# Transposes of the second attention layer moved from TensorE and ScalarE to DMA from SBUF to SBUF

### Which function is being tuned?

```python
x = x + attn_a(layernorm(x))          # first attention layer
x = x + ffn(layernorm(x))
x = x + attn_b(layernorm(x))          # second attention layer: the one changed
x = x + ffn(layernorm(x))             # the same weights again

def attn_b(x):                        # x: [2048, 1024] per core, 16 heads of 64
    q, k, v = heads(x @ Wq.T + bq), heads(x @ Wk.T + bk), heads(x @ Wv.T + bv)
    qf, kf = phi(q), phi(k)           # exp(u - |x|^2/2)/sqrt(128) + 1e-6, 128 features a head
    # in 16 chunks of 128 positions, S and z summed over the chunks before:
    #   out = (qf @ S + (qf @ kf.T * mask) @ v) / (qf @ z + rowsum(qf @ kf.T * mask) + 1e-6)
    #   S += kf.T @ v ;  z += sum(kf)
    return out @ Wo.T + bo
```

### What does the change do?

All three turns of the second attention layer become `dma_start_transpose` from SBUF to SBUF on SyncE's queue. The identity matmuls (`b_transposes`, `key_transposes`, `ob_transposes`) and the copies out of PSUM (`x_evac`, `kf_evac`, `o_evac`) are gone. `kfT` is laid out by chunk, so that one turn reads 1024 columns in a row. A store's wait for its own landing becomes a separate step, `stored`, and SyncE's list is written in the order in which the transfers are used. Waits for PSUM banks that the identity matmuls had used go over to the work that used the bank before them.

```diff
         e.dma_start_transpose(out=hqT[:, 1024 * j:1024 * j + 1024].rearrange("p (a t) -> p a t", t=128),
                               in_=hqb[:, 1024 * j:1024 * j + 1024]).then_inc(S["d_ht%d" % j], 16)
 
+    def b_turn(e, t):
+        e.wait_ge(S["a_bln"], t + 1)
+        if t >= 2:
+            e.wait_ge(S["p_bv"], 4 * (t // 2))
+        e.dma_start_transpose(
+            out=xnT[:].rearrange("p (a q) -> p a q", q=256)[:, :, 128 * (t % 2):128 * (t % 2) + 128],
+            in_=g["xln"][:, 1024 * (t % 2):1024 * (t % 2) + 1024]).then_inc(S["d_bx%d" % (t % 2)], 16)
+
+    def kf_turn(e, c):
+        if c % 2 == 0:
+            e.wait_ge(S["v_f"], 2 * c + 4)
+        if c:
+            e.wait_ge(S["p_kv"], 3 * c)
+        for r in range(2):
+            e.dma_start_transpose(
+                out=kf[:, 1024 * r:1024 * r + 1024].rearrange("p (h t) -> p h t", t=128),
+                in_=kfT[:, 2048 * (c % 2) + 1024 * r:2048 * (c % 2) + 1024 * r + 1024]).then_inc(S["d_kf%d" % r], 16)
+
+    def o_turn(e, c):
+        e.wait_ge(S["v_nd"], 3 * c + 3)
+        if c:
+            e.wait_ge(S["p_bo"], 2 * c)
+        e.dma_start_transpose(out=obT[:].rearrange("p (a t) -> p a t", t=128), in_=ob[:]).then_inc(S["d_ob"], 16)
+
     def ffn_stream(e, f, src, dst):
         for n in range(17):
             if n:
...
             if f == 0 and n < 14:
                 e.wait_ge(S["d_xs%d" % (n - 12)], 64)
                 e.dma_start(out=xs(n), in_=r2v[:, n - 12, :]).then_inc(S["d_bi%d" % (n - 12)], 16)
+            if f == 0 and n == 14:
+                b_turn(e, 0)
+                b_turn(e, 1)
             if f == 0 and n == 13:
                 e.wait_ge(S["v_hq"], 64)
                 for o, i in ((g["mask"][:], "c_mask_ec"), (bqk[:, 0:8], "bq_col"), (bqk[:, 8:16], "bk_col"),
...
         def store(c):
             e.wait_ge(S["v_bo"], 2 * c + 2)
             e.dma_start(out=r3v[:, c, :], in_=resid(c)).then_inc(S["d_bs%d" % (c % 2)], 16)
+
+        def stored(c):
             e.wait_ge(S["d_bs%d" % (c % 2)], 16 * (c // 2 + 1))
 
         load_norm(2)
...
             e.wait_ge(S["d_xs%d" % q], 64)
         load_resid(0)
         load_resid(1)
+        b_turn(e, 2)
+        b_turn(e, 3)
         for gg in range(8):
+            c = 2 * gg
             if gg < 6:
-                load_norm(2 * gg + 4)
+                load_norm(c + 4)
+                load_norm(c + 5)
+            kf_turn(e, c)
             if gg:
-                store(2 * gg - 1)
-                load_resid(2 * gg + 1)
-            if gg < 6:
-                load_norm(2 * gg + 5)
+                store(c - 1)
+            if gg < 7:
+                kf_turn(e, c + 1)
+            if gg:
+                stored(c - 1)
+                load_resid(c + 1)
             if gg == 6:
                 e.wait_ge(S["a_bln"], 16)
                 load_resid(14)
                 e.dma_start(out=xs(0), in_=r3v[:, 0, :]).then_inc(S["d_xl0"], 16)
+            o_turn(e, c)
             if gg == 7:
                 x_turn(e, 16)
-            store(2 * gg)
+            o_turn(e, c + 1)
+            store(c)
             if gg < 6:
-                load_resid(2 * gg + 2)
+                b_turn(e, c + 4)
+                b_turn(e, c + 5)
+                stored(c)
+                load_resid(c + 2)
             if gg == 6:
                 e.wait_ge(S["p_qk"], 64)
                 for j in range(4):
                     load_bias(e, 1, j)
                 e.wait_ge(S["p_uf"], 120)
                 e.dma_start(out=b2r[:], in_=dr["b2_rep"]).then_inc(S["d_fc"], 16)
+        stored(14)
         e.dma_start(out=xs(1), in_=r3v[:, 1, :]).then_inc(S["d_xl1"], 16)
         store(15)
+        stored(15)
         for n in (2, 3):
             e.dma_start(out=xs(n), in_=r3v[:, n, :]).then_inc(S["d_xl%d" % n], 16)
 
...
             if not first:
                 if (n - 1) % 16 > 0:
                     e.wait_ge(S["v_m2"], n - 1)
-                for k in range(3):
+                for k in range(4):
                     output_block(n - 1, k)
-                if last and f == 0:
-                    e.wait_ge(S["v_res"], 32)
-                    b_transposes(e, 0)
-                    b_transposes(e, 1)
-                output_block(n - 1, 3)
 
     def attn_b_tensor(e):
 
         def qk(gq, b):
             c = 2 * gq - 2
             if b == 0:
-                e.wait_ge(S["a_bxt"], 2 * gq + 2)
+                e.wait_ge(S["d_bx0"], 16 * gq + 16)
+                e.wait_ge(S["d_bx1"], 16 * gq + 16)
             if gq == 0:
                 if b >= 3:
                     e.wait_ge(S["a_qk"], b - 2)
...
                     e.wait_ge(S["v_bo"], 2 * c - 1 + half)
                 elif c % 2 == 0:
                     e.wait_ge(S["v_kv"], 3 * c + 4 + half)
-                elif c < 13:
-                    e.wait_ge(S["a_bxt"], c + 5 - half)
                 else:
                     e.wait_ge(S["v_vc"], 2 * c + 5 + half)
                 for ic in range(NIC):
                     m = e.matmul(yb32[1 - half], obT[:, 128 * ic:128 * ic + 128], proj_rhs(3, ic, half),
                                  start=(ic == 0), stop=(ic == NIC - 1))
                 m.then_inc(S["p_bo"], 1)
-
-        def key_transposes(c):
-            ci = c % 2
-            for r in range(2):
-                if c == 0:
-                    e.wait_ge(S["a_bxt"], 3 + r)
-                elif ci == 0:
-                    e.wait_ge(S["v_bo"], 2 * c - r)
-                else:
-                    e.wait_ge(S["v_kv"], 3 * c - 1 - r)
-                for i in range(8):
-                    o = 256 * (8 * r + i) + 128 * ci
-                    m = e.transpose(yb16[r][:, 128 * i:128 * i + 128], kfT[:, o:o + 128], ident[:])
-                m.then_inc(S["p_kt"], 1)
 
         def scores(c, q):
             ci, gg = c % 2, c // 2
...
                 m.then_inc(S["p_nd"], 1)
 
         def states(c):
-            e.wait_ge(S["a_kf"], 2 * c + 2)
+            e.wait_ge(S["d_kf0"], 16 * c + 16)
+            e.wait_ge(S["d_kf1"], 16 * c + 16)
             e.wait_ge(S["v_am"], 4 * c + 4)
+            if c == 0:
+                e.wait_ge(S["v_vc"], 4)
+            elif c % 2:
+                e.wait_ge(S["v_kv"], 3 * c)
+            else:
+                e.wait_ge(S["v_bo"], 2 * c)
             for j, (h0, h1) in enumerate(NDH):
                 for h in range(h0, h1):
                     m = e.matmul(kvb(j)[:, 65 * (h - h0):65 * (h - h0) + 65],
                                  kf[:, 128 * h:128 * h + 128], v65(c)[:, 65 * h:65 * h + 65], start=True, stop=True)
                 m.then_inc(S["p_kv"], 1)
-
-        def ob_transposes(c):
-            gg = c // 2
-            e.wait_ge(S["v_nd"], 3 * c + 3)
-            if c % 2:
-                e.wait_ge(S["a_ot"], c)
-            elif gg < 7:
-                e.wait_ge(S["a_qk"], 8 * gg + 13)
-            else:
-                e.wait_ge(S["v_am"], 4 * c + 6)
-            for i in range(8):
-                m = e.transpose(obt_bank[:, 128 * i:128 * i + 128], ob[:, 128 * i:128 * i + 128], ident[:])
-            m.then_inc(S["p_ot"], 1)
 
         e.wait_ge(S["d_bw"], 512)
         e.wait_ge(S["v_bc"], 1)
...
                 numerators(c + 1)
                 if gg < 7:
                     states(c + 1)
-                ob_transposes(c)
                 if gg < 7:
                     qk(gg + 1, 6)
                     qk(gg + 1, 7)
                 output(c)
-                ob_transposes(c + 1)
             if gg < 7:
                 features(gg + 1, 0)
                 features(gg + 1, 1)
...
                 features(gg + 1, 3)
                 values(c + 3)
                 features(gg + 1, 4)
-                if gg < 6:
-                    e.wait_ge(S["v_vc"], 2 * c + 8)
-                    b_transposes(e, c + 4)
-                    e.wait_ge(S["v_vc"], 2 * c + 7)
-                    b_transposes(e, c + 5)
                 for j in range(5, 8):
                     features(gg + 1, j)
             if gg >= 0:
...
 
         def features(gq, j):
             for p in (0, 1):
-                fT = qfT if j < 4 else kfT
                 q = j % 4
+                if j < 4:
+                    o = qfT[:, 1024 * q:1024 * q + 1024].rearrange("p (k h t) -> p k h t", h=2, t=256)[:, :, p, :]
+                    u = pb[PAIR[j % 3][p]][:].rearrange("p (k t) -> p k t", t=256)
+                else:
+                    o = kfT[:].rearrange("p (c h t) -> p h c t", c=2, t=128)[:, 4 * q + p:4 * q + p + 3:2, :, :]
+                    u = pb[PAIR[j % 3][p]][:].rearrange("p (k c t) -> p k c t", c=2, t=128)
                 e.wait_ge(S["p_uf"], 16 * gq + 2 * j + 2)
-                e.activation(fT[:, 1024 * q:1024 * q + 1024].rearrange("p (k h t) -> p k h t", h=2, t=256)[:, :, p, :],
-                             pb[PAIR[j % 3][p]][:].rearrange("p (k t) -> p k t", t=256), Act.Exp,
-                             bias=cst[:, 5:6], scale=1.0).then_inc(S["a_uf"], 1)
-
-        def kf_evac(c):
```

(64 more changed lines are left out.)

### What does the profiler show before the change?

How to read it: one execution, slowest core, us unless ns; L and a number is a source line. 1 busy time by engine, 2 the same in 40 slices (tenths; PEclk the granted TensorE clock), 3 DMA queues, 4 the chain that set the end, 5 groups by cost and what they waited for, 6 DMA issues and landing times.

```text
span 1759.7 us, 28995 instructions; the slowest of 8 cores (1738.7 to 1759.7 us)
## 1 busy us (share of the span) xinstructions
PE 1551.2 (88%) x9764; PEld 856.3 (49%) x9764; DVE 1190.0 (68%) x2119; ACT 1009.2 (57%) x1360; POOL 244.7 (14%) x272
## 2 busy tenths in 40 slices
PE   3387787866899999999987999999879999999998
PEld 2255555544344444444445666666534444444443
DVE  3276778878777777777733555555768777777872
ACT  4287786866555556555535666666535555546551
POOL 1000000000122121221100111111111121111210
PEclk9698998868899999999998999999989999999997
DMA  9997566655335565463241212121323424334232
GB/s 173 250 295 241 182 192 215 192 166 173 81 78 123 109 122 114 102 126 79 48 133 50 73 73 73 73 73 69 107 70 75 108 58 105 70 93 95 68 61 72
DMA packets 227106, 205.09 MB, mean 117 GB/s; under 512 B 174976, under 2 KB 175232, under 8 KB 226960
## 3 DMA queue, kind: packets, MB, share of 16 engines
q1 hardware_dynamic: 214736, 174.39, 36.1%
q0 software_dynamic: 12224, 28.84, 8.0%
HBM read 147.09 MB, written 31.46 MB: 101 GB/s over the span
## 4 chain that ended last, share of the span: by engine, by line
PE 62%; DVE 15%; DMA 8%; issue 7%; ACT 5%; SPq 1%; POOL 1%; DVEq 1%; ACTq 0%; POOLq 0%
PE pb L651 21%; PE pb L664 21%; PE pb L709 5%; DMA xt<-x 2%; PE pbf L750 2%; DMA warena<-wr_t 2%; PE pbf L768 2%; PE pb L750 2%; PE pb L575 2%; DVE sa L1288 1%; DMA r_hbm<-xt 1%; PE pb L768 1%; PE pb L734 1%; PE pbf L575 1%; DMA w<-w_t 1%
## 5 line engine op out<-in xcount | busy, mean ns | idle before, releaser
L651 PE MATMUL pb<-w,xqT 128*128 128x512 fp8e4 x2048 | 452.1, 382 | 15.1 <-DVE hbuf L1448 12.7
L664 PE MATMUL pb<-w,hqT 128*128 128x512 fp8e4 x2048 | 456.2, 384 | 3.7 <-DVE xt L1433 3.7
L651 PEld LDWEIGHTS pb<-w,xqT 128*128 128x128 bf16 x2048 | 199.3, 98 | 265.6 <-issue 33.5
L664 PEld LDWEIGHTS pb<-w,hqT 128*128 128x128 bf16 x2048 | 202.5, 99 | 252.1 <-issue 27.0
L1043 ACT ACTIVATE hbuf<-hbuf 128x1024 f32<-128x1024 f32 x128 | 135.1, 1056 | 289.9 <-DVE hbuf L1448 286.0
L1037 ACT ACTIVATE hq<-hq,cst 128x1024 bf16<-128x1024 f16 x128 | 136.5, 1137 | 64.9 <-DVE hq L1481 64.9
L1048 ACT ACTIVATE sqjunk<-hbuf 128x1024 fp8e4<-128x1024 f32 x128 | 135.3, 1057 | 12.0 <-ACT hbuf L1043 0.4
L1448 DVE SCALAR_TENSOR_TENSOR hbuf<-pb,warena 128x512 f32<-128x512 f32 x128 | 93.8, 747 | 53.4 <-PE pb L651 50.5
L1448 DVE SCALAR_TENSOR_TENSOR hbuf<-pb,fx,b1r 128x512 f32<-128x512 f32 x128 | 93.8, 747 | 49.2 <-PE pb L651 46.3
L709 PE MATMUL pb<-xnT,warena 128*128 128x256 bf16 x1024 | 119.3, 276 | 4.2 <-ACT kT L1089 3.9
L709 PEld LDWEIGHTS pb<-xnT,warena 128*128 128x128 bf16 x1024 | 99.8, 99 | 17.4 <-issue 4.6
(11 more groups left out here) (238 smaller groups left out, 2312.2 us busy)
## 6 DMA issues: line engine op xcount, KB each, us to landing
w<-w_t SPq DMA_DIRECT2D x32, 1024.0 KB, 16.9
xt<-r_hbm SPq DMA_DIRECT2D x53, 512.0 KB, 4.2
w<-w_t SPq DMA_DIRECT2D x30, 512.0 KB, 9.0
stage<-w_t SPq DMA_DIRECT2D x28, 512.0 KB, 7.5
r_hbm<-xt SPq DMA_DIRECT2D x25, 512.0 KB, 3.0
y<-xt SPq DMA_DIRECT2D x16, 512.0 KB, 3.3
r_hbm<-xt POOLq DMA_DIRECT2D x8, 512.0 KB, 7.7
xt<-x POOLq DMA_DIRECT2D x8, 512.0 KB, 10.4
```

The source lines that it names most:

```text
L651: m = e.matmul(pb[cb % 4][:], xqT[n % 2][:, 128 * ic:128 * ic + 128], W8[:, 4096 * cb + 512 * ic:4096 * cb + 512 * ic + 512], start=(ic == ...
L664: m = e.matmul(pb[4 + oh][:], hqT[:, 128 * hc:128 * hc + 128], W8[:, o:o + 512], start=(hc == 0), stop=(hc == 31))
```

### How fast was the old version?

| | before |
|---|---|
| timed runs | 1854.69, 1751.76 and 1844.79 us (median 1844.79) |
| profiled execution | 1760.77 us |
| its span, slowest core (core 4) | 1759.7 us |
| spans of the eight cores | 1738.7 to 1759.7 us |
| TensorE matmul busy | 1551.2 us (88%) |
| VectorE busy | 1190.0 us (68%) |
| ScalarE busy | 1009.2 us (57%) |
| chain that ended last | TensorE 62%, VectorE 15%, DMA 8%, ScalarE 5% |

### What did the forecast say?

The prediction took nearly gapless TensorE to bound the second attention layer. Removed transposes 28 us, plus gaps 7, less latency 7, made 28 us off the 1844.79 us median: 1816 us, range 1712 to 1838.

### What happened to the run time?

New time over old: 0.9826, so faster.

| | before | after |
|---|---|---|
| timed runs, us | 1749.4, 1751.76, 1844.79, 1854.69 | 1718.71, 1719.36, 1720.37, 1720.38 |
| profiled execution, us | 1760.77 | 1720.38 |
| span, slowest core, us | 1759.7 | 1719.3 |
| TensorE busy, us | 1551.2 | 1510.5 |
| ScalarE busy, us | 1009.2 | 952.0 |

The ratio is 0.9826, with a 95% interval of 0.9814 to 0.9838: 30.4 us off 1749.4 us.

The account below looks back on a forecast made before the run.

Parts of the forecast that it names:

- The base of the sum: Time of the kernel before from which the gain was taken: the median of the timed runs, 1844.79 us, giving 1816 us.
- 28 us of transposes on TensorE, at their busy time: Second attention layer: 62 batches of eight transposes leave TensorE, at 0.45 us each, shortening the stage by 28 us.
- 7 us of gaps that go: TensorE's waits ahead of the input's transposes and for ScalarE's copies: 1 us saved in each of seven groups.
- 7 us of latency that shows: DMA turns exposed at the layer's first turn and last output, plus occasional bank waits: 7 us added.
- The start of the layer as a cost: The layer's first DMA turn was counted as exposed latency, within the 7 us allowed for all such costs.
- ScalarE's copies are off the path: ScalarE loses its copies of the transposed operands in the second attention layer; no gain was credited for that.
- The other side: turns stuck in SyncE's queue: Turns behind waiting stores or loads delay the states 4 us in 15 chunks: 25 us slower; over 2% slower, chance 0.12.
- the sum of 28 us: Net gain forecast for the whole change: 28 us of transposes plus 7 of gaps less 7 of latency, 1.6%.
- within 2%: Outcome case for the whole kernel: time within 2% of the kernel before, chance 0.58.

### Why was the prediction right on the ratio and wrong on the time?

The main cause of the outcome, 30.4 us off 1749.4 us: the turns of the output (14.5 us when put back alone), of the input in the groups (10.3 us) and of the first two input tiles (8.2 us) left the chain that runs from TensorE over ScalarE back to TensorE. Most of it lies in the groups, whose stretch from first to last scores fell from 322.0 to 298.4 us. Turning the key features, half of all batches, gave nothing: with that turn alone put back on TensorE and ScalarE the kernel took 2.3 us less than the changed kernel, which is within the uncertainty of 3 to 4 us.

- **The base of the sum.** This is the step that failed. The prediction took its 28 us off the median of three timed runs, 1844.79 us, and came to 1816 us; the time is 1719.86 us. That median was one of two runs some 5% above the others: the profile from which all rows were taken was of 1760.77 us, and other runs of the kernel before took 1749.4 and 1751.76 us. Against these, 1816 us would be a slowdown. The prediction named 1724 us as what the sum gives on the lowest run, and that is 4 us from the result; but it made the other its likeliest case, and widened its range to 126 us to hold both.
- **28 us of transposes on TensorE, at their busy time.** In the groups TensorE's busy time fell by 23.0 us for 56 of the 62 batches, 0.41 us each, against 0.45 us in the prediction; so the size is right. That each is worth its busy time is wrong. Key transposes (13.5 us by the prediction's price) brought nothing that can be measured: without them the scores wait for VectorE's mask. The output's 16 batches (7 us) brought 14.5 us, of which 3.9 us are waits for their copies.
- **7 us of gaps that go.** Far more went, and nearly as much came. On one core, waits of 12.2 us for copies and for the banks of the identity matmuls went, and 4.9 us of waits for the last floor. In came 9.5 us of waits for the mask (10.1 us where it was 3.2 us, and 2.8 us where it was 0.2 us), 4.0 us for an exponential and 2.3 us for the key turn. TensorE's idle time in the groups is 26.4 us before and 26.4 us after.
- **7 us of latency that shows.** It was 2.3 us in the groups for the key turn, 3.9 us at the last output, where the copies had cost 3.0 us, and 5.5 us at the start of the layer, where the wait for ScalarE's norm had cost 4.8 us. That is 11.7 us in all, but 7.8 us of it stands where waits stood before.
- **The start of the layer as a cost.** It gained 5.3 us by the stages, and with the first two tiles' turn alone put back on TensorE and ScalarE the kernel took 8.2 us more. Before, TensorE stopped there for 4.8 us ahead of the feed-forward's last 16 matmuls and again for 4.8 us ahead of the last key projections, with the granted clock at 0.50 behind each stop; after, it stops for 5.5 us and 0.8 us.
- **ScalarE's copies are off the path.** Wrong, and the trace before would have told: ScalarE was busy 193 of 322 us in the groups, but the last exponentials, the floor and the next scores follow each other closely, and the two input copies stood ahead of six of the exponentials. Fourteen idle copies put there alone made the changed kernel 22.2 us slower. The transposes at the same place, put back alone, made it 2.5 us slower, within the uncertainty.
- **The other side: turns stuck in SyncE's queue.** It did not happen. The states waited for a key turn in three of 15 chunks, 2.3 us in all.

That the sum of 28 us came out near 30.4 us is luck: it credited the key features with 13.5 us that they did not bring, and priced the output, the input and the start of the layer too low, and these errors cancelled. The chance of 0.58 on "within 2%" went to the right side.

The Trainium skill (VectorE: DVE Perf Modes, Rules for kernel authors) advises TensorE for a 128x128 transpose where PSUM will do as a destination, and DMA otherwise. These runs split that by place, and the measurement decides: for the key features both ways took the same time, for the output the DMA was 14.5 us faster although PSUM would do. The Trainium skill (TensorE: Matmul & The Clock Gate, Part 4: PE-mode transpose) gives about 275 ns for one in a kernel; in this trace one lasts 220 ns from start to end, but eight in a row start within 0.45 us, and it is that figure by which their cost on TensorE goes.

### What carries over to other kernels?

Price a removed instruction by what stood behind it: put one part of the change back at a time, and the half of the work that was worth nothing shows at once. An engine with 60% of busy time can still set the end where its work is serial with the next stage; look at what follows the last of its instructions, not at its share. When work is put back or taken away on one engine alone, look at what the other one does in the meantime: idle copies on ScalarE alone cost twice what the copies and TensorE's transposes cost together. Before taking a base from a median, set it beside the profiled execution's time: where they are 5% apart, as 1844.79 and 1760.77 us are here, the rows speak for only one of them.

### What did the runs show of the hardware?

- With idle copies on ScalarE alone, TensorE worked 3.6 us at granted clock 1.00, waited 2.19 us, worked 0.83 us at 1.00 and waited 0.97 us, in which the clock fell; it was 0.50 in the next 0.8 us and 0.73 in the 4 us behind them, and 32 matmuls took 4.78 us, not 3.65 us. That followed in five of six groups. Where TensorE had its transposes too, the first wait was 0.65 us, and it followed in two of six groups; in the kernel before, with the same 0.65 us but scores that did not wait for the mask behind it, in none.
- After the 5.54 us wait at the start of the changed layer the granted clock was 0.50 (the lower level, 1.2 GHz) for 5 us, and the first 112 projection matmuls took 15.14 us, not the 12.39 us that they took before:

```profile
904.00:910.20 6.20, 0.69 (x4) 0.10 (x1) 4.84 (x11) 2.37 (x2) 0.55 (x1) 0.91 0.57 136
910.20:915.20 5.00, 4.96 (x24) 3.58 (x25) 0.76 (x1) 0.84 (x2) 1.14 (x2) 0.50 0.89 238
```

- Sixty-two more DMA turns of 256 KB in some 350 us of the layer, beside its loads and stores, landed in 3.2 to 3.7 us (median of each kind on core 3), near the 3.3 us of the feed-forward's turns. The layer's own loads and stores of the residual, 512 KB each, took longer to land, here before and after:

```profile
rx<-r_hbm SPq DMA_DIRECT2D x7, 512.0 KB, 3.7
rx<-r_hbm SPq DMA_DIRECT2D x7, 512.0 KB, 4.8
r_hbm<-rx SPq DMA_DIRECT2D x7, 512.0 KB, 2.6
r_hbm<-rx SPq DMA_DIRECT2D x7, 512.0 KB, 3.4
```
